# The window mask of half the heads moves from TensorE to VectorE in a transformer layer

## What was changed

For the first pair of heads (heads 0 and 1 of a step) the mask matmuls are left out. VectorE waits for the scores of that pair, adds the two triangles to the side chunks of both banks in one instruction, in place, drains, and then takes the minimum. The second pair is as before.

```diff
+MASK_PE = (1,)

     def scores(u, pair):
...
         for at, n, j in runs:
             for sub in range(2):
                 rows = slice(64 * sub, 64 * sub + 64)
-                t.matmul(bank(k, 2 * pair + sub, 128 * j, 128 * n), k.qT[rows, f, 128 * (b % 6):128 * (b % 6) + 128],
-                         k.kT[rows, f, 128 * at:128 * (at + n)], start=True, stop=False, skip_group_check=True)
-        side = [j for j, c in enumerate(ch) if c != 1]
-        w = 256 if len(side) == 2 else 128
-        a = 384 if ch[0] == 0 else 512
-        for sub in range(2):
-            at = 512 * (2 * pair + sub) + 128 * side[0]
-            out = bass.AP(k.ps, at, [[4096, 128], [256, w // 128], [1, 128]])
-            m = t.matmul(out, k.cb[:, 256:384], k.cb[:, a:a + w], start=False, stop=True, skip_group_check=True)
+                m = t.matmul(bank(k, 2 * pair + sub, 128 * j, 128 * n), k.qT[rows, f, 128 * (b % 6):128 * (b % 6) + 128],
+                             k.kT[rows, f, 128 * at:128 * (at + n)], start=True, stop=pair not in MASK_PE, skip_group_check=True)
+        if pair in MASK_PE:
+            side = [j for j, c in enumerate(ch) if c != 1]
+            w = 256 if len(side) == 2 else 128
+            a = 384 if ch[0] == 0 else 512
+            for sub in range(2):
+                at = 512 * (2 * pair + sub) + 128 * side[0]
+                out = bass.AP(k.ps, at, [[4096, 128], [256, w // 128], [1, 128]])
+                m = t.matmul(out, k.cb[:, 256:384], k.cb[:, a:a + w], start=False, stop=True, skip_group_check=True)
         m.then_inc(k.s_s, 1)
...
+    def mask(u):
+        ch = chunks_of(u // 4)
+        side = [j for j, c in enumerate(ch) if c != 1]
+        n = len(side)
+        a = 384 if ch[0] == 0 else 512
+        q.wait_ge(k.s_s, 2 * u + 1)
+        x = bass.AP(k.ps, 128 * side[0], [[4096, 128], [512, 2], [256, n], [1, 128]])
+        v.tensor_tensor(x, x, bass.AP(k.cb, a, [[640, 128], [0, 2], [128, n], [1, 128]]), op=ALU.add)
...
         if 0 <= u < 4 * NBLK:
+            mask(u)
+            v.drain()
             row_min(u, 0)
```

## The program it belongs to

```python
x = x + 0.5 * ffn(layernorm(x))          # 8 experts, the best one per token
x = x + attn(layernorm(x))
x = x + 0.5 * ffn(layernorm(x))

def attn(x):                             # x: 32 x 2048 x 1024, 16 heads of 64
    q, k, v = split(x @ w_qkv)
    # blocks of 128 queries; keys: the block before, its own, the one after (384)
    scores = einsum("bhnqd,bhnkd->bhnqk", qb, kw) * scale
    rel_ok = abs(ki - 128 - qi) <= 128   # ki 0..383, qi 0..127
    scores = where(rel_ok & in_range, scores, -inf)
    out = softmax(scores) @ vw
    return out @ w_proj + b_proj
```

## Baseline

| | before |
|---|---|
| median of 3 runs | 2633.73 us |
| profiled execution, its time | 2645.79 us |
| span of the profiled core (the slowest) | 2643.9 us |
| spans of the 8 cores | 2560.9 to 2643.9 us |
| TensorE (PE) busy over the span | 2236.2 us, 85% |
| VectorE (DVE) busy | 1771.0 us, 67% |
| ScalarE (ACT) busy | 1279.2 us, 48% |
| GpSimd (POOL) busy | 1128.9 us, 43% |

### Profiler output for the unedited kernel

One profiled execution on the slowest core, in us unless ns is written; L12 is line 12 of the kernel. 1 busy time (PEld: TensorE's weight loads), 2 busy tenths in 40 slices (PEclk: granted clock), 3 DMA queues, 4 the chain that ended last, 5 costly groups with the idle time before them and its releaser, 6 DMA issues.

```text
span 2643.9 us, 65042 instructions; the slowest of 8 cores (2560.9 to 2643.9 us)
## 1 busy us (share of the span) xinstructions
PE 2236.2 (85%) x20786; PEld 1411.2 (53%) x20786; DVE 1771.0 (67%) x3830; ACT 1279.2 (48%) x3375; POOL 1128.9 (43%) x1514
## 2 busy tenths in 40 slices
PE   1333399996999999999999999999999998479897
PEld 1222254453666666666666666666666665244453
DVE  2666433333688888888878878878778877556665
ACT  3877322221566555555555555555555555112221
POOL 0222200002455555555555455455455555345454
PEclk9999999998999999999999999999999999699999
DMA  7999667846111112112121121112112106477686
GB/s 174 240 257 255 182 228 232 232 159 156 53 34 50 57 42 65 56 43 66 38 61 50 49 66 49 49 49 63 52 50 61 37 30 191 165 204 249 222 258 204
DMA packets 112993, 315.93 MB, mean 119 GB/s; under 512 B 24288, under 2 KB 24672, under 8 KB 105632
## 3 DMA queue, kind: packets, MB, share of 16 engines
q1 hardware_dynamic: 62992, 159.36, 19.8%
q0 software_dynamic: 39456, 133.80, 18.6%
q10 hardware_dynamic: 10224, 18.62, 1.9%
HBM read 214.08 MB, written 125.18 MB: 128 GB/s over the span
## 4 chain that ended last, share of the span: by engine, by line
PE 63%; DMA 9%; DVE 8%; issue 7%; ACT 5%; DVEq 3%; another core or an unknown queue 3%; POOL 1%; ACTq 1%; SPq 0%; POOLq 0%
PE PS L459 15%; PE PS L535 12%; PE PS L548 8%; PE PS L541 7%; PE PS L495 5%; DMA xa<-x 5%; PE PT L510 4%; PE PS L487 4%; PE PS L563 4%; ACT p L985 2%; PE PT L432 2%; DVE nmin L805 2%; DMA xpg<-xs 1%; DMA ysg<-ys,slot 1%
## 5 line engine op out<-in xcount | busy, mean ns | idle before, releaser
L985 ACT ACTIVATE p<-PS,nmin 128x384 bf16<-128x384 f32 (+1 forms) x1024 | 571.6, 564 | 577.9 <-DVE nmin L805 564.0
L1107 POOL TENSOR_SCALAR p<-p,rec 128x384 bf16<-128x384 bf16 (+1 forms) x1024 | 567.1, 569 | 547.4 <-DVE rec L812 545.3
L805 DVE TENSOR_REDUCE nmin<-PS 128x2 f32<-128x768 f32 (+1 forms) x512 | 469.8, 918 | 267.4 <-PE PS L495 237.0
L535 PE MATMUL PS<-xnT,wqk 128*128 128x256 bf16 x4096 | 492.8, 274 | 7.3 <-ACT vtok L995 2.5
L535 PEld LDWEIGHTS PS<-xnT,wqk 128*128 128x128 bf16 x4096 | 392.0, 98 | 53.5 <-issue 9.6
L459 PE MATMUL PS<-wl,xlT 128*128 x1136 | 264.1, 386 | 26.7 <-DVE yo L798 15.8
L548 PE MATMUL PS<-wp,aT 128*128 128x512 bf16 x1024 | 245.5, 383 | 41.1 <-ACT kT L1003 13.0
L832 DVE COPY pT<-PT 128x768 bf16<-128x768 bf16 (+1 forms) x512 | 272.0, 531 | 7.0 <-PE PT L510 3.7
L459 PE MATMUL PS<-wk,xsT 128*128 x1136 | 261.0, 384 | 1.4 <-issue 1.0
L510 PE MATMUL PT<-cb_sb,p 128*128 128x128 bf16 x2944 | 249.2, 220 | 13.7 <-POOL p L1107 13.1
L541 PE MATMUL PS<-wv,xnT 128*128 128x512 bf16 x1024 | 241.8, 379 | 8.5 <-ACT qT L1001 8.2
(11 more groups left out here) (116 smaller groups left out, 3248.5 us busy)
## 6 DMA issues: line engine op xcount, KB each, us to landing
xa<-x SPq DMA_DIRECT2D x64, 512.0 KB
xb<-x SPq DMA_DIRECT2D x64, 512.0 KB, 4.5
xpg<-xs SPq DMA_DIRECT2D x71, 256.0 KB
ys<-yst ACTq DMA_DIRECT2D x71, 256.0 KB, 3.5
xlg<-xs SPq DMA_DIRECT2D x71, 256.0 KB
wk<-ew POOLq DMA_DIRECT2D x16, 1024.0 KB, 13.6
wkc<-wk SPq DMA_DIRECT2D x16, 1024.0 KB, 6.0
x<-x SPq DMA_DIRECT2D x64, 256.0 KB, 4.6
```

Of the source, the lines that this page charges most:

```text
L535: m = t.matmul(bank(k, out, 256 * a, 256), k.wqk[:, kk, 128 * (f0 + a):128 * (f0 + a + 1)], k.xnT[:, g % 2, kk, :], start=(kk == 0), stop= ...
L805: v.tensor_reduce(k.nmin[:, u % 4, 2 * pair:2 * pair + 2], bass.AP(k.ps, 1024 * pair, [[4096, 128], [512, 2], [1, w]]), axis=AX.X, op=ALU. ...
L985: a.activation(k.p[:, u % 4, w * h:w * (h + 1)], bank(k, h, 0, w), AF.Exp, bias=k.nmin[:, u % 4, h:h + 1], scale=-1.0, accum_out=k.sums[:, ...
L1107: m = p.tensor_scalar(x, x, k.rec[:, u % 4, h:h + 1], 1.0, op0=ALU.mult, op1=ALU.mult)
```

## A guess before measuring

The prediction took TensorE to set the attention stage's pace. Of 0.27 us saved per step, at most 69 us over 256 steps, waits return 0.23 us: net gain near 10 us, so 2624 us, range 2582 to 2668 us.

## On the chip

Change in run time: +2.5%.

The changed kernel takes 2706.26 us (median of 4 runs, 2695.4 to 2716.98) where the kernel before, on the same chip, takes 2635.24 us. The ratio is 1.0254 (95% interval 1.0214 to 1.0293): slower by 2.5%, some 67 us by the ratio and 71 us by the medians. The traced execution took 2695.4 us; its slowest core spans 2693.7 us.

The account below looks back on a forecast made before the run.

Parts of the forecast that it names:

- The gain: Attention stage, TensorE: removing one of two mask matmul pairs per step saves 0.27 us, at most 69 us over 256 steps.
- The size of the addition: VectorE, ahead of the first pair's minimum: addition with drain takes 0.78 us per step; that minimum comes about 0.5 us later.
- The step that failed: Attention stage: VectorE's 1.22 us idle per step absorbs the addition, 97% busy; TensorE's waits give back 0.23 of 0.27 us.
- The rival: Attention stage: VectorE saturates, evictions and reciprocals late in most steps, each 0.12 us longer, about 2665 us; slower: chance 0.36.

## Afterwards

### Why the prediction was wrong

It forecast 2624 us, 0.4% faster, in a range of 2582 to 2668 us; the kernel took 2706.26 us, 2.5% slower.

The main cause of the measured outcome: the addition on VectorE costs about twice what the matmuls' removal gains. It makes VectorE's minima and evictions late, those make ScalarE's evictions late, and TensorE waits for the banks: its idle time rose from 0.26 to 0.59 us per step. With the matmuls removed and nothing in their place (the first pair unmasked) the kernel took 2600.71 us, 0.9831 of the time before; with the addition put in and the matmuls kept 2750.87 us, 1.0367; with both, the change, 1.0254.

**The gain.** The prediction took 0.27 us per step for the removal, at most 69 us. The removal alone gave 45 us, 0.17 us per step. The mask pair had held TensorE for 0.23 us, but some of that went into longer waits for GpSimd's scaling of P (8.4 to 20.5 us in 1200 us of the stage) and for ScalarE's q and k evictions (27.9 to 32.4 us).

**The size of the addition.** Right: 0.78 us per step had been estimated from a residual addition of 679 ns. The addition takes 695 ns, the minimum starts 0.76 us behind its start, and VectorE's busy time per step rose by 0.73 us, from 5.14 to 5.88 us (0.66 us the addition, 0.07 us longer layer-norm writes). The 0.5 us by which the first minimum was to come later are right too: its end moved from a median 1.06 to 1.84 us behind scores that come 0.23 us earlier. The Trainium skill, page "VectorE: DVE Perf Modes", section "The TRN2 errata", gives an fp32 tensor-tensor addition of N columns as (N+151)/0.96 ns, 691 ns for 512, among figures for instructions that read SBUF. The trace agrees for this addition, which reads PSUM (695 ns), and less closely for one on a scratch tile in SBUF (707 ns).

**The step that failed.** The prediction read VectorE's mean idle time of 1.22 us per step as room that the addition could fill, leaving VectorE 97% busy, and let TensorE lose 0.23 us per step to waits, on average, less than the gain. Charged alone, the addition cost 0.38 us per step. VectorE never got to 97%: over 1200 us of the stage it is 89% busy (81% before) and still idles 0.71 us per step. There was less room than the mean says. Of the idle time before, a mean 0.48 us per step stood ahead of the first minimum, where the addition went, and hardly any of it in two of every four steps (0.09 and 0.02 us). Where there was some, it was a wait for scores, and the addition needs the scores: in three of every four steps it starts a median 0.11 us behind them. In the two steps of four with layer-norm statistics the second minimum already started a median 0.9 us behind its scores; now it starts 1.5 us behind. An addition on a scratch tile that waits for no scores still cost 2.2%, against 3.7% in the banks, so the larger part of the cost, as far as the intervals tell, is VectorE's time itself, and the rest the place behind the scores. Moving the mask to the second pair instead of the first left the loss as it was (1.0207, an interval of 1.0085 to 1.0328).

The way back to TensorE was wrong as well. The prediction looked only at VectorE's own evictions, and gave them under 1 us to spare; in the trace of before they have a median 1.52 us. The tight path was another: ScalarE works in order, and its q/k eviction stands behind two exponentials that wait for VectorE's minimum; before the change the q evictions already left a median 0.14 us. TensorE's waits for the q/k eviction grew from 27.9 to 72.2 us in 1200 us, those for VectorE's evictions of the transposes from 1.7 to 14.4 us. With the eviction moved ahead of the exponentials the change took 1.0015 of the time before; but the same move brought the kernel before to 0.9862, so the change still lost 1.6% there.

**The rival.** The sentence on the other side had the direction, with VectorE's evictions and reciprocals late in most steps, but 0.12 us per step and 2665 us: half the size, 0.23 us per step measured between 800 and 2000 us. It also took saturation of VectorE as the condition; the loss came with VectorE 89% busy.

How the remaining loss splits between late minima, late evictions of the transposes and late reciprocals was not isolated; the waits for the transposes' evictions are the largest of TensorE's, 44.4 us in 1200 us, once ScalarE's order is out of the way.

### What to carry to other kernels

Idle time of a second engine that ends in a wait for the first is not room, and its mean hides the steps that have none: price an added instruction by the steps in which that engine is already late, and by what stands behind it in the next in-order queue. Before moving work off the busiest engine, follow each bank it waits for back through every in-order engine to the instruction that is to be made later, and note which of these evictions has least to spare; here it was ScalarE's, not that of the engine that got the work. The Trainium skill, page "Perfetto Trace Analysis", section "Identifying the Most-Contended Engine", says to optimise first the engine with the highest occupancy, but to judge TensorE's headroom by its FLOPs and its weight loads and not by matmul busy share. Before the change TensorE's weight loads filled 64% of the stretch from 800 to 2000 us and VectorE was 81% busy. Taking the mask of one pair off TensorE alone gave 0.9831 of the time, putting it on VectorE alone 1.0367: both engines limited this stage, and the addition was the dearer of the two.

### What the runs showed of the hardware

VectorE's layer-norm write of 128 x 1024 is not of one length: in the changed kernel's timeline one takes 0.54 us while GpSimd is idle and another 2.35 us while GpSimd runs its 2.12 us bias addition beside it. That holds throughout both traces. All writes with no GpSimd instruction beside them (54 of 128 before, 51 after) took 0.53 to 0.55 us, and all beside that bias addition alone (33 and 29) 1.36 to 2.37 us. The mean over 800 to 2000 us went from 1066 ns before to 1220 ns after. No run here separated the two engines, so what they meet at is not shown.
